# Turning x, y and the gated up rows with transposing DMAs on the SyncE queue

### What does this kernel compute?

```python
h = tok_ref(x, log_dt, log_w_real, w_imag, 512)        # (32, 256, 512)
xn = layernorm(h)                                      # over 512
scores = einsum('bci,bcj->bij', xn, xn)                # 512 x 512 a batch
h = h + einsum('bij,bcj->bci', softmax(scores), xn)
y = layernorm(h)                                       # 8192 rows of 512
top, chosen = top_k(y @ router_w.T, 2)                 # 8 experts, gates = softmax(top)
up = silu(y_bf16 @ w1[e]) * (y_bf16 @ w3[e])           # 128 wide, bf16
h = h + sum over the chosen e of gate * (up @ w2[e])
```

### What was edited?

The six groups of transposes on TensorE and the six copies out of PSUM are gone. In their place SyncE issues six transposing transfers a step, SBUF to SBUF, 128 x 1024 elements of 16 bits each. `y_hi` and `y_lo` become halves of one tile `y`, so that one transfer turns both parts of a block. TensorE's waits for copied tiles become waits for the transfers. x_hi and x_lo are written only once the transfers of the batch before have read them. The cores of the edits:

```diff
@@ tower, sync
             def step(t, u, v, a):
+                def store(b, c):
+                    sp.wait_ge(result_ready, HC * b + c + 1)
+                    sp.dma_start(out[bass.ds(b, 1), c * P:(c + 1) * P, :].rearrange("o p l -> (o p) l"),
+                                 row(b, c)).then_inc(stored, DMA)
+                def turn_hidden(b, c):
+                    if not (isinstance(b, int) and b == 0):
+                        sp.wait_ge(down_ready, HC * b + c - 1)
+                        sp.sem_inc(sp_held, 1)
+                    sp.wait_ge(hidden_ready, 4 * b + 2 * c + 2)
+                    sp.sem_inc(sp_held, 1)
+                    sp.dma_start_transpose(W["hidden_t"][:, c, :, :], W["hidden"][:, c, :, :].rearrange("t e f -> t (e f)"))\
+                        .then_inc(hidden_t_here[c], DMA)
+                def turn_y(b, c):
+                    if not (isinstance(b, int) and b == 0):
+                        sp.wait_ge(up_ready, 4 * b + 2 * c - 2)
+                        sp.sem_inc(sp_held, 1)
+                    sp.wait_ge(y_hi_ready, HC * b + c + 1)
+                    sp.sem_inc(sp_held, 1)
+                    sp.wait_ge(y_lo_ready, HC * b + c + 1)
+                    sp.sem_inc(sp_held, 1)
+                    sp.dma_start_transpose(W["yt"][:, c, :, :, :].rearrange("l n k t -> l (n k) t"),
+                                           W["y"][:, c, :, :].rearrange("t n l -> t (n l)")).then_inc(yt_here[c], DMA)
+                def turn_x(n):
+                    if t is not None:
+                        sp.wait_ge(context_ready, HC * t + HC)
+                        sp.sem_inc(sp_held, 1)
+                    sp.wait_ge((x_hi_ready, x_lo_ready)[n], HC * a + HC)
+                    sp.sem_inc(sp_held, 1)
+                    sp.dma_start_transpose(W[("xt_hi", "xt_lo")[n]][:].rearrange("j c k n -> j (c k) n"),
+                                           W[("x_hi", "x_lo")[n]][:].rearrange("n c l -> n (c l)")).then_inc(xt_here[n], DMA)
+                if u is not None:
+                    turn_y(u, 0)
+                if v is not None:
+                    turn_hidden(v, 1)
+                if u is not None:
+                    turn_y(u, 1)
                 if a is not None and not (isinstance(a, int) and a == 0):
                     sp.wait_ge(x_turned, HC * a)
                     sp.dma_start(W["h"][:], T["h_t"][:, bass.ds(a, 1), :, :].rearrange("a o m h -> a (o m) h"))\
                         .then_inc(h_here, DMA)
-                for b, c in ((v, 0), (v, 1)):
...
+                if v is not None:
+                    store(v, 0)
+                if u is not None:
+                    turn_hidden(u, 0)
+                if v is not None:
+                    store(v, 1)
+                if a is not None:
+                    turn_x(0)
+                    turn_x(1)
@@ tower, tensor
                 def router(c):
-                    pe.wait_ge((yt_dve, yt_act)[c], u + 1)
+                    pe.wait_ge(yt_here[c], DMA * u + DMA)
...
                 def down(b, c):
-                    pe.wait_ge(hidden_t_ready, HC * b + c + 1)
+                    pe.wait_ge(hidden_t_here[c], DMA * b + DMA)
...
                     if c == 0:
                         pe.wait_ge(p_lo_ready, LC * t + LC)
+                        for n in range(2):
+                            pe.wait_ge(xt_here[n], DMA * t + DMA)
```

More of the change, by code:

```diff
@@ L544, in tower @@
     A, F, G_BANK, O_BANK = PS[0:2], PS[2:6], PS[6], PS[7]
-    turned16 = PS[6][:].bitcast(F16)
-    turned_b = PS[6][:].bitcast(BF16)
     weights_here = sem("weights_here")
@@ L556, in tower @@
     x_lo_ready = sem("x_lo_ready")
[L557 to L560, removed]
+    xt_here = [sem("xt_hi_here"), sem("xt_lo_here")]
     scores_ready = sem("scores_ready")
@@ L571, in tower @@
     y_lo_ready = sem("y_lo_ready")
-    y_turned = sem("y_turned")
-    yt_dve = sem("yt_dve")
-    yt_act = sem("yt_act")
+    yt_here = [sem(f"yt_here{c}") for c in range(HC)]
     router_ready = sem("router_ready")
@@ L581, in tower @@
     hidden_ready = sem("hidden_ready")
-    hidden_turned = sem("hidden_turned")
-    hidden_t_ready = sem("hidden_t_ready")
+    hidden_t_here = [sem(f"hidden_t_here{c}") for c in range(HC)]
     down_ready = sem("down_ready")
@@ L591, in tower @@
     pool_held = sem("pool_held")
+    sp_held = sem("sp_held")
     def row(b, c):
@@ L663, in step @@
                         pool.wait_ge(x_hi_ready, HC * a + c + 1)
+                        if c == 0 and not (isinstance(a, int) and a == 0):
+                            pool.wait_ge(xt_here[1], DMA * a)
                         G.tensor_tensor(W["x_lo"][:, c, :], W["whole"][:, c, :], W["x_hi"][:, c, :], ALU.subtract)\
@@ L685, in scores @@
                 def scores(i):
[L686 to L689, removed]
+                    if i < 2:
+                        pe.wait_ge(x_hi_ready, HC * t + HC)
+                        pe.wait_ge(x_lo_ready, HC * t + HC)
+                        if not (isinstance(t, int) and t == 0):
+                            pe.wait_ge(h2_ready, HC * t - 1 + i)
                     else:
@@ L810, in step @@
                     scores(1)
-                if u is not None:
-                    turn_y(0)
                 if v is not None:
                     down(v, 0)
-                if u is not None:
-                    turn_y(1)
                 if t is not None:
@@ L824, in step @@
                     turn_probs(1)
-                if v is not None:
-                    turn_hidden(v, 1)
                 if t is not None:
@@ L847, in step @@
                     context(1)
-                if a is not None:
-                    turn_x("x_hi", 0, x_hi_ready, x_hi_turned)
                 if u is not None:
                     up(1, 1)
[L852 to L855, removed]
             run(pe, step)
@@ L867, in exp @@
                                  accum_out=W["row_sum"][:, i:i + 1]).then_inc(exp_ready, 1)
[L869 to L872, removed]
                 def probs_hi(i):
@@ L892, in normalise @@
                     act.wait_ge(norm_ready[n], HC * b + c + 1)
+                    if n == 0 and c == 0 and not (isinstance(b, int) and b == 0):
+                        act.wait_ge(xt_here[0], DMA * b)
                     for to in ("whole", hi):
@@ L900, in gap_exp @@
                     S.activation(W["gap_exp"][:], W["gap"][:], ACT.Exp).then_inc(gap_exp_ready, 1)
[L902 to L905, removed]
                 def warm_exp():
@@ L914, in step @@
                     probs_hi(0)
-                if u is not None:
-                    copy_yt()
                 if t is not None:
@@ L941, in step @@
                     silu(1, 1)
-                if a is not None:
-                    copy_xt_lo()
                 if t is not None:
@@ L986, in probs_lo @@
                                     W["p_hi"][:, :, cols], ALU.subtract).then_inc(p_lo_ready, 1)
[L988 to L991, removed]
                 def top_two():
@@ L1029, in hidden @@
                     last.then_inc(hidden_ready, 1)
[L1031 to L1034, removed]
                 def add_context(c):
@@ L1042, in result @@
                     V.tensor_tensor(row(b, c), O_BANK[:], row(b, c), ALU.add).then_inc(result_ready, 1)
[L1044 to L1047, removed]
                 if t is not None:
@@ L1069, in step @@
                     probs_lo(1)
-                if v is not None:
-                    copy_hidden(v, 1)
                 if t is not None:
@@ L1097, in step @@
                     moments(1, t, 1, row(t, 1))
-                if a is not None:
-                    copy_xt_hi()
                 if u is not None:
                     hidden(u, 1, 0)
-                    copy_hidden(u, 0)
                 if u is not None:
@@ L1181, in build @@
                 "probs": ([P, LC, L], F32), "p_hi": ([P, LC, L], F16), "p_lo": ([P, LC, L], F16),
-                "y_hi": ([P, HC, L], F16), "y_lo": ([P, HC, L], F16),
+                "y": ([P, HC, 2, L], F16),
                 "yt": ([P, HC, 2, LC, P], F16), "silu": ([P, 2, 512], F32),
@@ L1191, in build @@
             })
+            W["y_hi"], W["y_lo"] = W["y"][:, :, 0, :], W["y"][:, :, 1, :]
             W["rows"] = T["h_t"][:].rearrange("p b m h -> p b (m h)").rearrange("p b (c l) -> p b c l", c=HC)
```

### What did one profiled run look like?

One profiled execution on the slowest core, in us unless ns is written; L12 is line 12 of the kernel. 1 busy time (PEld: TensorE's weight loads), 2 busy tenths in 40 slices (PEclk: granted clock), 3 DMA queues, 4 the chain that ended last, 5 costly groups with the idle time before them and its releaser, 6 DMA issues.

```text
span 1115.7 us, 22895 instructions
## 1 busy us (share of the span) xinstructions
PE 999.6 (90%) x6818; PEld 604.1 (54%) x6912; DVE 909.1 (81%) x2350; ACT 731.1 (66%) x1205; POOL 393.6 (35%) x617
## 2 busy tenths in 40 slices
PE   0039999679999999999999999999999999999996
PEld 0039899435555555555555555555555555555553
DVE  8989999457888888888888888888888888888885
ACT  5536666556677777766767776676677667666653
POOL 1436666633333333333333333333333333333311
PEclk9999999889999999999999999999999999999999
DMA  1002222640110000000000000000000000000101
GB/s 34 0 24 66 64 66 63 76 76 29 39 39 38 38 38 38 38 38 38 38 38 38 38 38 38 38 38 38 38 38 38 38 38 38 38 38 38 44 21 38
DMA packets 34417, 45.19 MB, mean 41 GB/s; under 512 B 12640, under 2 KB 22240, under 8 KB 34400
## 3 DMA queue, kind: packets, MB, share of 16 engines
q1 hardware_dynamic: 24912, 41.84, 10.3%
q0 software_dynamic: 9488, 3.15, 2.5%
HBM read 15.09 MB, written 16.78 MB: 29 GB/s over the span
## 4 chain that ended last, share of the span: by engine, by line
PE 56%; ACT 8%; issue 8%; DVE 6%; POOL 4%; POOLq 0%; ACTq 0%; DVEq 0%
PE bank L64 12%; PE bank L784 10%; PE bank L805 5%; PE bank L730 5%; PE bank L732 5%; PE bank L731 5%; PE bank L696 4%; PE bank L697 4%; PE bank L698 4%; ACT yt L871 3%; ACT x_hi L894 2%; DVE stats L965 2%; ACT p_hi L876 2%; POOL scale L653 2%; PE bank L768 1%
## 5 line engine op out<-in xcount | busy, mean ns | idle before, releaser
L784 PE MATMUL bank<-up,yt 128*128 128x512 bf16 x961 | 232.9, 379 | 3.4
L651 POOL TENSOR_SCALAR scale<-moments 128x1 f32<-128x1 f32 x128 | 28.3, 221 | 522.4 <-DVE moments L968 519.6
L518 PE MATMUL mix<-p,q 128*128 128x128 f32 x512 | 103.5, 284 | 78.5 <-DVE q L475 78.5
L784 PEld LDWEIGHTS bank<-up,yt 128*128 128x128 f16 x1024 | 98.8, 98 | 100.0 <-DVE hidden L1025 0.6
L1025 DVE SCALAR_TENSOR_TENSOR hidden<-bank,gates,silu 128x128 bf16<-128x128 f32 x512 | 140.7, 343 | 1.6 <-ACT silu L881 1.5
L876 ACT ACTIVATE p_hi<-bank 128x512 f16<-128x512 f32 x128 | 76.1, 594 | 83.4 <-PE bank L64 79.5
L518 PEld LDWEIGHTS mix<-p,q 128*128 128x128 f32 x512 | 79.0, 195 | 83.8 <-issue 83.8
L805 PE MATMUL bank<-down,hidden_t 128*128 128x512 bf16 x481 | 116.1, 383 | 3.4 <-DVE hidden_t L1033 1.7
L881 ACT ACTIVATE silu<-bank 128x512 f32<-128x512 f32 x128 | 76.3, 596 | 56.1 <-PE bank L784 55.7
L985 DVE TENSOR_TENSOR p_lo<-bank,p_hi 128x512 f16<-128x512 f32 x128 | 88.3, 690 | 18.2 <-ACT p_hi L876 17.1
L518 PE MATMUL mix<-p,q_part 128*128 128x128 f32 x512 | 100.3, 278 | 0.0
(11 more groups left out here) (162 smaller groups left out, 2165.1 us busy)
## 6 DMA issues: line engine op xcount, KB each, us to landing
out<-h_t SPq DMA_DIRECT2D x64, 256.0 KB, 2.0
h<-h_t SPq DMA_DIRECT2D x31, 512.0 KB, 2.9
c<-in_c SPq DMA_DIRECT2D x128, 64.0 KB, 2.2
up<-in_w POOLq DMA_DIRECT2D x16, 128.0 KB, 4.2
down<-in_w POOLq DMA_DIRECT2D x1, 1024.0 KB, 10.1
h_t<-in_log_dt SPq DMA_DIRECT2D x1, 128.0 KB, 2.9
h_t<-in_w_imag SPq DMA_DIRECT2D x2, 64.0 KB, 2.5
h_t<-in_log_w_real SPq DMA_DIRECT2D x2, 64.0 KB, 2.3
```

What stands on the lines that cost most here:

```text
L518: last = nc.tensor.matmul(PS[2 * p + s][:, h * P:(h + 1) * P], W[term][s][:, h, :, :].rearrange("p a1 a0 -> p (a1 a0)"), W["p"][p][:, :, s ...
L784: last = mm(F[2 * half + w][:], W["yt"][:, c, 0, k, :], W["up"][:, k, half, w, :], start=(k == 0), stop=(k == LC - 1))
```

### How long did it take before?

| | |
|---|---|
| median of 3 runs | 1117.68 us (1117.09 to 1118.62) |
| profiled execution, its time | 1117.56 us |
| profiled execution, its span | 1115.7 us |
| mean granted TensorE clock | 0.990 |
| TensorE matmul busy | 999.6 us (90%) |
| VectorE busy | 909.1 us (81%) |
| ScalarE busy | 731.1 us (66%) |
| GpSimd busy | 393.6 us (35%) |
| transfers on the hardware queue | 41.84 MB, 10.3% of 16 engines' span |

### What did the forecast say?

TensorE was taken as the bound: 2.7 us a batch saved, against a 4.1 us router wait for turned y, loses 1.4 us a batch, 42 us in all, giving 1160 us, range 1055 to 1300.

### Did it help?

Change in run time: +2.7%.

The changed kernel takes 1146.38 us (median of four runs, 1142.94 to 1150.94) beside 1117.38 us of the kernel before: 1.0267 times, 95% interval 1.0247 to 1.0287. Its profiled execution, the fastest of the four, took 1142.94 us, with a span of 1141.1 us.

The account below looks back on a forecast made before the run.

Parts of the forecast that it names:

- A microsecond taken from its stream is a microsecond off the time unless a new wait opens.: TensorE, busy 394.70 of 400 us, bounds the stretch; removing six groups of transposes saves 2.7 us a batch, some 80 in all.
- The router would start at 629.2: With five groups of turns gone ahead of it, the router moves from 631.46 to 629.2, 2.25 us earlier.
- A turned transfer at 2.0 us: Each queued transposing transfer of 256 KB takes 2.0 us, somewhat over twice a plain one; each batch loses 1.4 us.
- the forecast's own sum: Second turned y lands at 626.2 plus three transfers plus 1.1 us; at 2.0 us each, 633.3, a router wait of 4.1.
- slack: Four of the six transfers a batch can land late without holding TensorE; the router's two turned y cannot.
- break-even: Time per turned transfer at which the router's wait cancels the saving of a batch: near 1.55 us.
- The rival: transfers at the plain rate, and a time of 1061 us: At 0.9 us a transfer the router waits 0.8 us, each batch gains 1.9, time 1061 us; any faster outcome had 0.29.

### Why was the prediction right on the outcome and wrong on the way?

**The main cause.** The forecast was 1160 us, slower; the changed kernel took 1146.38 beside 1117.38 us, 29 us more. Taking the turns (the transposes on TensorE) away freed no time, because two waits stand side by side at the head of each step: the turns had run while the first of them passed, and the change brought the second. One is a chain on the other engines, from the end of context (the last attention product of a batch) through the second layer norm, the load of the exp table and exp to the first turn of the next batch's probabilities: 8.15 us before and 8.26 us after, with 2.25 us of turns in TensorE's stream there before and 2.21 us of idle time in that place after. The other is the landing of the second turned y, third in the queue, which the router needs. With the transfers left out after the first batch the kernel still took 1133.92 us beside 1116.32 of the kernel before, measured along with it; with the transfers kept and the normalisation of y's second block left out, which cuts the chain from 8.26 to 6.2 us, 1143.74; with both left out, 1056.54. On top, TensorE's granted clock fell behind the new idle time: filling that with useless turns brought the kernel from 1146.38 to 1130.06 us. So some 16 of the 29 us are the clock; of the other 13 about 9 are steps of 27.7 instead of 27.4 us, and the rest lies at the two ends of the pipeline.

**"A microsecond taken from its stream is a microsecond off the time unless a new wait opens."** So the forecast began, and then it looked for the new wait only at the router. TensorE was busy for 98.7% of the stretch, but a busy engine that is exactly as long as a chain beside it gains nothing by having less to do. VectorE and ScalarE were set aside as not the bound; the chain runs through them, and with the copies out of PSUM gone from both it was no shorter (8.26 us). The rows to read were there in the trace before: end of context at 621.52 us, turn of the probabilities at 629.67 us, and the division that it needs ending at 629.62 us.

**"The router would start at 629.2."** The forecast let the router, which had started at 631.46, move up by the 2.25 us of the five groups of turns ahead of it. This is the step that failed. The first turn of the probabilities and a score stand ahead of the router in TensorE's order, and the chain holds them. In the changed kernel the router starts 10.04 us after context at full clock, and 9.94 us in the kernel before, not 2.25 us earlier; with the chain cut by 2 us it started 8.01 us after context.

**A turned transfer at 2.0 us.** The forecast added three transfers in a row at 2.0 us each and 1.1 us fixed, 7.1 us from the first y to the landing of the second. That was over-sized. The three transfers started 1.59 and 1.57 us apart and the last landed after 2.8 us, so the last y came 1.59 + 1.57 + 2.8 = 5.96 us after the first issue. With 5.96 the forecast's own sum gives a wait of 3.0 us, less the 2.7 saved, 0.3 us a batch. That agrees with the step at full clock, 27.71 us against 27.40, so of the two waits the forecast had the one at the router right (with the chain cut, the router's second half did wait 2.46 us for that y); the transfers of x and of the gated up rows, to which it gave slack, held TensorE up for 2.8 us in the whole run. (Its break-even, stated as near 1.55 us a transfer, comes to 1.53 by its own sum.) The Trainium skill, "DMA: Bandwidth & Descriptors", section "Latency and other measured facts", gives 261 GB/s for transposing transfers whose middle dimension is not contiguous, by which I had estimated 1.0 us, and 350 to 400 GB/s where it is; the trace does not agree, 256 KB every 1.57 us being 167 GB/s.

**The rival: transfers at the plain rate, and a time of 1061 us.** Wrong: with no transfers at all after the first batch the kernel took 1.0154 times the one before. A fast transfer alone could not have turned the result; only with the chain shortened too did such a gain appear (1056.54 us).

**The clock.** Not in the forecast, and the largest single part of the loss, about 16 us by the medians. That 1160 us came near 1146.38 was luck: a transfer priced too high stood in for a clock that was left out.

### What carries over to other kernels?

Before work is taken off the busiest engine, measure the chain on the other engines that ends at the engine's next dependent instruction: if the chain is as long as the work in front of that instruction, the work is free and its removal buys idle time. Where two waits end side by side, undoing either alone shows little, and only the experiment that takes away both tells what the change was worth. A new idle gap on TensorE can cost more than its length, since the clock may fall behind it, as it did here for some 16 us; useless work in the gap is a cheap test of that.

### What did the runs show of the hardware?

In the changed kernel TensorE stood idle for 2.21 us once in a step of 27.7 us, and in 13 of 28 such steps its granted clock fell soon behind that gap. Behind the gap that ended at 611.83 us the granted clock was 0.50, the 1.2 GHz level, for about 3 us, and matmuls of 512 columns started 0.43 us apart (612.49, 612.92) where they start 0.21 to 0.22 us apart at 2.4 GHz (605.14, 605.35). The Trainium skill, "TensorE: Matmul & The Clock Gate", section "Wait — 56ns, not 53.3ns?", has 426.7 and 215.7 ns for that spacing at the two clocks, and the trace agrees. With useless turns in the gap no step of the pipeline showed a fall, and none did with the transfers and the normalisation both left out, where the longest wait of a regular step was about 0.7 us; with the idle time moved to the router (2.46 us a step) the clock fell again, to 0.964 in the mean.

A transposing transfer of 128 x 1024 elements of 16 bits, 256 KB, was no plain copy: it occupied the issuing queue's row for 1.23 us where a store of 256 KB shows 0.35 us, and landed after 2.7 to 2.8 us where the store in the same kernel took 2.2. Six of them a batch raised the mean busy share of the DMA engines from 0.10 to 0.34. The Trainium skill, "Advanced Engine Details and Errata", section "X-Bar Transpose (TRN2)", calls them as fast as regular transfers; the trace does not agree.
